# A non-local layer and a graph layer in one kernel: the first layer moved one query group ahead, and another division of the splits

**Profiler page.** The page is one execution under the profiler, slowest core; times in us unless marked ns, Lnnn a source line. Parts: engine busy times, 40 slices in busy tenths (PEclk is TensorE's granted clock), DMA queues, the critical chain, the costliest instruction groups (busy, mean ns, idle before and its releaser), DMA issues.

```text
span 5831.7 us, 131827 instructions
## 1 busy us (share of the span) xinstructions
PE 5114.1 (88%) x54528; PEld 3005.2 (52%) x54528; DVE 4677.3 (80%) x8033; ACT 3370.8 (58%) x5057; POOL 3359.9 (58%) x2951
## 2 busy tenths in 40 slices
PE   5777999779997799978999689996999969999799
PEld 2333555436554455644555355563555625555466
DVE  8876888678886798857888688885888858898676
ACT  4554666546665466654666456664566645666455
POOL 3453666646666466664666556664566745667433
PEclk8987999889998899978999799996999969999899
DMA  0000000000000000000000000000000000000000
GB/s 20 8 8 1 5 7 7 9 1 5 7 7 8 2 5 6 9 6 2 5 7 9 6 2 7 7 9 3 2 7 7 9 3 2 3 3 4 2 5 5
DMA packets 17188, 34.26 MB, mean 6 GB/s; under 512 B 3600, under 2 KB 4304, under 8 KB 16592
## 3 DMA queue, kind: packets, MB, share of 16 engines
q1 hardware_dynamic: 16592, 25.85, 1.7%
HBM read 17.45 MB, written 8.39 MB: 4 GB/s over the span
## 4 chain that ended last, share of the span: by engine, by line
PE 59%; DVE 27%; POOL 6%; issue 5%; ACT 2%; SPq 0%; POOLq 0%; DMA 0%; ACTq 0%; DVEq 0%
PE acc_ps L394 15%; DVE max_part L1171 11%; DVE w_rest L1202 7%; PE row_ps L346 7%; PE row_ps L343 6%; PE row_ps L347 6%; PE col_ps L370 6%; PE col_ps L371 6%; PE col_ps L367 4%; POOL w_rest L940 3%; PE acc_ps L398 2%; PE acc_ps L397 2%; DVE neg_max L1176 1%; PE proj_ps L496 1%; DVE max_cols L1192 1%
## 5 line engine op out<-in xcount | busy, mean ns | idle before, releaser
L940 POOL TENSOR_TENSOR w_rest<-w_exp 128x512 f16<-128x512 f32 x2560 | 2953.6, 1165 | 1920.9 <-ACT w_exp L728 1833.0
L1171 DVE TENSOR_REDUCE max_part<-row_ps 128x1 f32<-128x512 f32 x4096 | 2757.4, 685 | 955.9 <-PE row_ps L347 534.8
L728 ACT ACTIVATE w_exp<-col_ps,scales 128x512 f32<-128x512 f32 x2048 | 1408.7, 688 | 1275.0 <-PE col_ps L371 1214.5
L394 PE MATMUL acc_ps<-v,w_exp 128*128 128x65 f16 (+1 forms) x14336 | 1741.5, 209 | 310.2 <-POOL w_rest L940 217.2
L728 ACT ACTIVATE w_exp<-col_ps,scales_now 128x512 f32<-128x512 f32 x2048 | 1406.1, 687 | 786.0 <-PE col_ps L367 782.3
L394 PEld LDWEIGHTS acc_ps<-v,w_exp 128*128 128x128 bf16 x14336 | 1247.9, 100 | 993.1 <-POOL w_rest L940 301.1
L394 PE MATMUL acc_ps<-v,w_rest 128*128 128x65 f16 (+1 forms) x14336 | 1726.4, 208 | 0.0
L394 PEld LDWEIGHTS acc_ps<-v,w_rest 128*128 128x128 f16 x14336 | 1214.8, 100 | 414.7 <-issue 36.5
L1202 DVE TENSOR_TENSOR w_rest<-w_exp 128x512 f16<-128x512 f32 x1536 | 1283.4, 836 | 61.0 <-ACT w_exp L728 61.0
L343 PE MATMUL row_ps<-k,q 96*128 96x512 f16 x2048 | 807.9, 395 | 151.3 <-DVE max_part L1171 131.8
L346 PE MATMUL row_ps<-k1a,q1a 128*128 128x512 f16 x2048 | 827.0, 404 | 105.2 <-DVE max_part L1171 96.0
(11 more groups left out here) (163 smaller groups left out, 4876.5 us busy)
## 6 DMA issues: line engine op xcount, KB each, us to landing
x_sb<-x_dram SPq DMA_DIRECT2D x128, 128.0 KB, 2.8
out_dram<-out_sb SPq DMA_DIRECT2D x64, 128.0 KB, 2.3
w_stat<-wstat_dram SPq DMA_DIRECT2D x1, 192.0 KB, 2.5
w_proj<-weights_dram SPq DMA_DIRECT2D x1, 144.0 KB, 2.7
bank<-bank_dram SPq DMA_DIRECT2D x1, 128.0 KB, 2.1
g_bias<-g_bias_dram SPq DMA_DIRECT2D x1, 64.0 KB, 2.3
ident<-ident_dram SPq DMA_DIRECT2D x1, 64.0 KB, 2.4
w_out<-out_w_dram SPq DMA_DIRECT2D x1, 32.0 KB, 2.1
```

Of the source, the lines that this page charges most:

```text
L394: mm = pe.matmul(at, part, values, start=False, stop=last, skip_group_check=True)
L728: act.activation(w_exp[layer][:, t % PER, :], col_bank_of(layer, t, two_cols(b, layer, g)), ACT.Exp, scale=by).then_inc(exp_ready[layer], 1)
L940: pool.tensor_tensor(w_rest[layer][:, c, :], w_exp[layer][:, c, :], upper(exp_upper[layer], c, 0, GROUP), ALU.subtract)\
L1171: v.tensor_reduce(max_part[layer][:, i, kt:kt + 1], row_bank_of(layer, i, two), AX_X, ALU.max)\
```

**Timings so far.**

| what | value |
|---|---|
| time, median of 3 runs (lowest to highest) | 5827.05 us (5826.37 to 5839.29) |
| the profiled execution: time, span | 5833.52 us, 5831.7 us |
| PE (TensorE matmul) busy | 5114.1 us, 88% |
| DVE (VectorE) busy | 4677.3 us, 80% |
| ACT (ScalarE) busy | 3370.8 us, 58% |
| POOL (GpSimd) busy | 3359.9 us, 58% |
| chain that ended last, by engine | PE 59%, DVE 27%, POOL 6%, issue 5%, ACT 2% |

**Computes.**

```python
# layer 0
g_x, theta_x, phi_x = conv1x1(x, g_w, g_b), conv1x1(x, theta_w, theta_b), conv1x1(x, phi_w, phi_b)   # 32 channels
f = jnp.einsum('bcn,bcm->bnm', theta_x, phi_x)
y = jnp.einsum('bnm,bcm->bcn', softmax(f, axis=-1), g_x)
f1 = jnp.einsum('bcn,ck->bnk', phi_x, mb)                    # bank of 256 columns
y1 = jnp.einsum('bnk,ck->bcn', softmax(f1 * 32 ** -0.5, axis=-1), mb)
x1 = conv1x1(y, W_w, W_b) + x + conv1x1(y1, Wz1_w, Wz1_b)
# layer 1
f = jnp.einsum('bic,bcj->bij', x1^T, x1)                     # 4096 x 4096 an image
out = einsum('bij,bjc->bic', softmax(f, axis=-1), x1^T @ weight)^T + x1
```

**Patch.** Layer 0 of image b+1 now runs one query group ahead of layer 1 of image b: a pair slot has layer 1's group s and layer 0's group s+1, for s = 0 to 6. The last slot, the stage between and the first slot of an image are gone. In their place stand `graph_last` (layer 1's last group alone, with all the inputs and first row maxima of layer 0 of the image after next beside it) and `graph_fill` (layer 0's first group of that image alone, with all the inputs and first row maxima of layer 1 beside it). In both, the side work is dealt out over the steps, a little after each. Layer 0 of image 0 has eight solo slots, in which GpSimd takes three of the four splits of a key group and VectorE one; before, they took two each. Further: the scales are in three buffers in place of copies; the image's peak over partitions goes through a transpose on TensorE and a reduction on VectorE in place of a GpSimd all-reduce; ScalarE copies x1 into the output tile, to which VectorE adds layer 1's sums. In the diff, the functions that are removed are left out; ScalarE's and VectorE's parts follow the same order as those shown.

```diff
-    POOL_CHUNKS = {"solo": ((0, 2), (0, 2)), "pair": ((0, 2, 3), (0, 2)), "edge": ((0, 2, 3), (0, 2, 3))}
+    POOL_CHUNKS = {"solo": ((0, 2, 3), (0, 2)), "pair": ((0, 2, 3), (0, 2)), "edge": ((0, 2, 3), (0, 2, 3))}
+
+    ROWS0_AT, ROWS1_AT, VALUES0_AT, FILL_TAIL = 6, 2, 6, 6
...
-        x1_full = sb("x1_full", [P, GROUP], F32)
+        x1_full = sb("x1_full", [P, 2, GROUP], F32)
...
-            return b == B - 1 if layer == 1 else b == 0 and g < NG - 1
+            return b == B - 1 if layer == 1 else b == 0 or g == 0
...
+            def rows0(e, r, two_rows=True):
+
+                kt, i = divmod(r, PER)
+                if i == 0:
+                    keys0_wait(e, kt)
+                if r == 0 and e > 0:
+                    pe.wait_ge(row_free[1], tile0(e - 1, 1, 0) + 2)
+                    pe.wait_ge(row_free[0], tile0(e, 0, 0) + 2)
+                    pe.sem_inc(y_seen, 1)
+                row_tile(e, 0, 0, kt, i, two_rows)
...
+            def fill0(e, u):
+
+                kt, c = divmod(u, PER)
+                if c == 0 and kt < NK:
+                    project_image(e, kt)
+                if u >= VALUES0_AT and (u - VALUES0_AT) % PER == 0 and u < VALUES0_AT + NC:
+                    project_values(0, e, (u - VALUES0_AT) // PER)
+                if u >= ROWS0_AT:
+                    rows0(e, u - ROWS0_AT)
...
                 for kt in range(NK - 1):
                     for c in range(PER):
                         step(1, b, s, kt, c, False)
-                        step(0, e, s - 1, kt, c, False)
+                        step(0, e, s + 1, kt, c, False)
...
+            def graph_last(b, e, f):
 
                 g = NG - 1
...
+                for u in range(NC + FILL_TAIL):
+                    kt, c = divmod(u, PER)
+                    if b is not None and u < NC - PER:
+                        step(1, b, g, kt, c, False)
+                    elif b is not None and u < NC:
+                        end_step(1, b, g, u - NC + PER, False, None)
+                    if u == 2:
+                        if b is not None:
+                            turn_rows(0, e, g, max_rows_ready[1], group_no(b, g) + 1)
+                        else:
+                            turn_rows(0, e, g, peak_all_ready, f + 1)
+                    if u == 4:
+                        project_out(e, g)
+                    if u == 7 and b is not None:
+                        turn_rows(1, b, g - 1, yt_free[0], group_no(e, g) + 2)
+                    if f is not None:
+                        fill0(f, u)
+                if f is not None:
+                    for k in range(PER + BC):
+                        if k == PER and b is not None:
+                            pe.wait_ge(exp_ready[1], tile0(e, 1, 0))
+                        if b is not None:
+                            first_end(0, f, k, k < BC,
+                                      lambda: turn_maxima_0(f, 0, yt_free[1], group_no(b, g) + 1))
+                        else:
+                            first_end(0, f, k, k < BC,
+                                      lambda: turn_maxima_0(f, 0, yt_free[0], group_no(e, g) + 2))
+
+            def graph_fill(b, e, f):
+
+                two_rows = f is None
+
+                def beside(u):
+                    if u >= ROWS1_AT and u < ROWS1_AT + NC:
+                        rows1(e, u - ROWS1_AT, two_rows)
+                    if u % PER == 3 and u < NC:
+                        project_values(1, e, u // PER)
+                    if u == 7 and b is not None:
+                        if f is not None:
+                            turn_rows(1, b, NG - 1, bank_max_ready, group_no(f, 0) + 1)
+                        else:
+                            turn_rows(1, b, NG - 1, yt_free[1], group_no(b, NG - 1) + 1)
+
+                for u in range(NC + BC):
+                    kt, c = divmod(u, PER)
+                    if f is not None and u < NC - PER:
+                        step(0, f, 0, kt, c, False)
+                    elif f is not None:
+                        if b is not None:
+                            end_step(0, f, 0, u - NC + PER, False,
+                                     lambda: turn_maxima_0(f, 1, yt_free[1], group_no(e, 0) + 1))
+                        else:
+                            end_step(0, f, 0, u - NC + PER, False,
+                                     lambda: turn_maxima_0(f, 1, bank_max_ready, group_no(f, 0) + 1))
...
+                    beside(u)
                 for k in range(PER):
...
+            for g in range(NG):
+                solo_slot_0(0, g)
+            graph_last(None, 0, 1)
+            graph_fill(None, 0, 1)
             for b in range(B - 1):
...
+                for s in range(NG - 1):
                     pair_slot(b, b + 1, s)
...
+                f = b + 2 if b + 2 < B else None
+                graph_last(b, b + 1, f)
+                graph_fill(b, b + 1, f)
             for g in range(NG):
...
+                solo_slot_1(B - 1, g)
+            turn_rows(1, B - 1, NG - 1, yt_free[1], group_no(B, 0))
 
...
+            def residual(b, g):
+
+                cols = bass.ds(g * GROUP, GROUP)
+                if g == 0:
+                    act.wait_ge(out_stored, (group_no(b, 0) + 1) * 16)
+                act.wait_ge(x1_ready, group_no(b, g) + 2)
+                act.activation(out_sb[:, cols], x1[0:C, cols], ACT.Copy).then_inc(residual_ready, 1)
 
...
+            def graph_last(b, e, f):
                 g = NG - 1
+                pool.wait_ge(bank_split_ready[0], group_no(f or B, 0))
+                if b is not None:
+                    clear_max_rows(b, g - 1)
+                    pool.wait_ge(q1b_cleared, group_no(b, g) + NG)
                 for kt in range(NK):
...
+                    if b is not None:
+                        for c in POOL_CHUNKS["edge"][1]:
+                            split(b, 1, g, kt, c)
+                        pool.wait_ge(split_ready[1][3], group_no(b, g) * NK + kt + 1)
+                    if f is not None:
+                        stack0_lo(f, kt)
+                        pool.wait_ge(stack0_ready, group_no(f, kt) + 2)
+                if b is not None:
+                    clear_max_rows(b, g)
+                    pool.wait_ge(q1b_cleared, group_no(b, g) + NG + 1)
+                x1_lo(e, 0)
+                x1_lo(e, 1)
+                pool.wait_ge(x1_lo_ready, group_no(e, 1) + 2)
...
+            def graph_fill(e, f):
                 for kt in range(NK):
...
+                    if f is not None:
+                        for c in POOL_CHUNKS["edge"][0]:
+                            split(f, 0, 0, kt, c)
+                        pool.wait_ge(split_ready[0][3], group_no(f, 0) * NK + kt + 1)
+                    if kt + 2 < NK:
+                        x1_lo(e, kt + 2)
+                        pool.wait_ge(x1_lo_ready, group_no(e, kt + 2) + 2)
+                if f is not None:
+                    split_bank(f, 0)
...
+            def peak_of_image(b):
+                v.wait_ge(peak_psum_ready, b + 1)
+                v.tensor_reduce(peak_all[:, :], turn_ps[:, 0:P], AX_X, ALU.max).then_inc(peak_all_ready, 1)
...
                 if layer == 0:
                     v.tensor_copy(y_t[:, :], turn_ps[0:C, :]).then_inc(yt_free[0], 1)
                 else:
-                    if g == 0:
-                        v.wait_ge(out_stored, (group_no(b, 0) + 1) * 16)
-                    v.tensor_tensor(out_sb[:, cols], turn_ps[0:C, :], x1[0:C, cols], ALU.add)\
+                    v.wait_ge(residual_ready, group_no(b, g) + 1)
+                    v.tensor_tensor(out_sb[:, cols], turn_ps[0:C, :], out_sb[:, cols], ALU.add)\
                         .then_inc(yt_free[1], 1)
...
+            def fill0(e, u):
+
+                kt, c = divmod(u, PER)
+                if u == 0:
+                    scale_bias(e)
+                    image_lo(e, 0)
+                if c == 0 and kt + 1 < NK:
+                    image_lo(e, kt + 1)
+                if u > VALUES0_AT and (u - VALUES0_AT) % PER == 1 and u <= VALUES0_AT + NC:
+                    values(e, 0, (u - VALUES0_AT) // PER)
+                if u >= ROWS0_AT:
+                    rows0(e, u - ROWS0_AT)
...
+                for u in range(NC + BC):
+                    kt, c = divmod(u, PER)
+                    if f is not None and u < NC - PER:
+                        step(0, f, 0, kt, c, False, "edge")
+                    elif f is not None:
+                        end_step(0, f, 0, u - NC + PER, False, "edge")
+                    beside(u)
                 for k in range(PER):
...
```

More of the change, by code:

```diff
@@ L307, in _ @@
                 sp.dma_start(dst, src).then_inc(weights_loaded, 16)
-            for g in range(NG - 2):
+            load_next(0, 0)
+            load_next(0, 1)
+            load_next_last(0)
+            for g in range(2, NG - 1):
                 load_next(0, g)
-            load_next_last(0)
-            load_next(0, NG - 2)
-            with sp.Fori(0, B - 2) as b:
```

(204 more changed lines are left out.)

474 lines of the change are left out of this document (143 added, 331 removed).

**Estimate beforehand.** It took changes of image as chains of waits with no engine at its peak, pair slots as TensorE-bound, solo slots as VectorE-limited. Terms -192, -20, -28 and +21 sum to -219, giving 5608 us; predicted 5610, between 5530 and 5705.

**After the run.** Slower: a run takes 1.2% more time than it did.

The changed kernel takes 5898.98 us (median of 4 runs, 5894.8 to 5900.29), beside 5829.42 us for the kernel before on the same chip: a ratio of 1.0115, with a 95% interval of 1.0098 to 1.0133. It is 1.15% slower, clear of the noise; the forecast was 5610 us. The profiled execution took 5899.47 us, its span is 5897.7 us.

The account below looks back on a forecast made before the run.

Parts of the forecast that it names:

- six changes of image: Between images: moving the work under two stages saves 32 us each time, six times, -192 us.
- the change of image 0: At image 0, where the fill has no layer 1 group beside it: a gain of 20 us.
- the solo slots: VectorE is the limit; moving half its splits to GpSimd gives 4 us a slot, seven times, -28 us.
- the pair slots: Bound by TensorE, they keep their work but lose the light slot: +3 us, seven times, +21 us.
- 200 us at a change of image become 168: Last slot, stage between and first slot, 200 us of engine waits, become two stages of 168 us.
- `graph_last` 83: Layer 1's last group with side work: 83 us, with GpSimd's splits in one chain with the inputs.
- `graph_fill` 85: Layer 0's first group with side work: 85 us, bound by VectorE at near nine tenths.
- that likeness: In `graph_last`, splits on GpSimd stand in one chain with the inputs, as in the old first slot; hence 83 us.
- 126 us on VectorE: At a change of image VectorE keeps its 126 us: some 50 in `graph_last`, 76 in `graph_fill`.
- the way to the other side: In both new stages, side work holds up attention: 100 us or more each, kernel 5860 us; slower given 0.05.
- the light pair slot: The pair slot in which layer 1 made no maxima ahead; losing it costs 3 us a stage.

**Why the prediction was wrong.**

The prediction gave 5610 us (5530 to 5705); measured were 5898.98 us, 1.15% above the kernel before. Its sum was -192 us for six changes of image, -20 for the change of image 0, -28 for the solo slots and +21 for the pair slots. In the two profiled executions the six changes gave -35.6 us, the start with image 0 -31.2 in place of -48, the end -6.4, and the pair slots cost 139.2.

**Main cause.** In `graph_last`, GpSimd's program puts the subtraction for the low part of the next image's keys (k) in front of the next key group's first split (the subtraction that makes the second 16-bit part of exp). It waits for ScalarE's copy of k; that copy stands in ScalarE's program behind two exps, which wait for TensorE's logits; and TensorE waits for the split. This is a ring that every key group goes round once, in 12 to 14 us; in the one read, GpSimd is idle for 3.7 us before k and TensorE for 3.6 us before the split. The stage takes 101 to 104 us. With only that order changed, so that the first split goes ahead of the two subtractions, the stage took 64.4 to 67.5 us, the wait for k fell from 23.1 to 3.6 us in a stage, and the kernel took 5700.28 us, 199 us less and 2.1% below the kernel before.

**The two new stages.** It was argued that 200 us at a change of image become 168: `graph_last` 83, since its splits share GpSimd with the inputs as in the old first slot, `graph_fill` 85, bound by VectorE. They became 194 to 198. The step that failed is that likeness. The old first slot had the same order on GpSimd, but its ScalarE copied k behind one exp of the next key group: GpSimd waited 0.67 us for k, and a key group took 9.0 us. In `graph_last` ScalarE copies k behind two such exps, 6.8 us after TensorE had ended the projection for it; GpSimd waited 3.7 us, and a key group took 14.0 us. That ScalarE's place for k makes the difference is read from the code and the two traces, and no run changed it alone; a part is the lower granted clock, 0.62 in that key group of `graph_last` and 1.00 in that of the old first slot. To change GpSimd's order was enough to break the ring: a key group then took 8.2 us. The work per engine, 126 us on VectorE, was near what was measured (117 us: 39.04 + 78.06), but a sum of busy times says nothing of a ring. The prediction named as the way to the other side that the side work could hold the attention group up at every step, with 100 us or more for each stage; the 5% that it gave to a slower kernel was too little. `graph_fill` was a VectorE stage as said: 93 us, and 86 to 91 us with GpSimd's order changed there too; that kernel took 5658.47 us. With both orders changed a change of image took 153 to 158 us, so the 168 could be had, but not in the order written.

The Trainium skill, Perfetto Trace Analysis, section Optimization Strategy, says that the same gap coming again and again on the engine that should be full can mean too few buffers. The trace has such a gap, up to 3.6 us of TensorE in each of eight key groups, 25.4 us in a stage, but here it was the order on another engine: no buffer was added when the gap went.

**The pair slots.** They were to lose 3 us a stage; they lost 19.9. One term was too small and another was missed; both are read from the traces, and no run tests them. The 3 us were for the light pair slot. It was the one without layer 1's row logits, 61 to 62 us; now it is the one without layer 0's, which need half the matmuls, and it takes 69.0 us: +7. The missed term is the first pair slot, which grew from about 73 to 85 to 88 us, since layer 1's start-up (last row maxima, their turning, first exps) now stands alone behind `graph_fill`: in the trace, 9.4 us from the copy of layer 0's sums, which ends at 1277.6, to the first pair slot's sums on TensorE at 1287.0:

```profile
1276.75 0.34 PE row_ps L341
...
1286.97 0.77 PE acc_ps L389 x6
```

Before, the start-up of layer 0 lay between the last steps of layer 1.

**The solo slots.** Three of four splits on GpSimd were to give 4 us a slot. They gave nothing: from the first group's sums to the seventh's 256.2 us before, 257.7 us after. VectorE was on the chain, with its maxima and splits at 24% each of that stretch's chain before, but with half its splits gone the chain went over GpSimd's two adjoining splits (2.2 us), TensorE and exp, and took as long; the granted clock there is 0.87 after and 0.92 before. With two splits on GpSimd put back alone in the changed kernel the slots took as long (293.0 us from the first group's sums to the eighth's, and 292.5), though that kernel took 5923.87 us, 25 us more; that lies in later stages, and why is open.

**What was right, and what hid the loss.** At the start, the change of image 0 gained 30 us (20 forecast). And the change took out a cost to which the prediction gave no term: 13.2 to 14.1 us for each image around GpSimd's reduction over partitions, on the path of the splits. With the reduction left out of the kernel before, that kernel took 5720.87 us, 105 us less, of which 11 came at the change of image 0; so the 30 us there are in part luck. So the new order, without that gift, would have cost about 66 + 105 = 171 us; this sum is argued, as the reduction was not put back into the changed kernel. The gift counts on the other side too: the kernel with both orders changed is at 5658.47 us, inside the range of the prediction and 167 us below the kernel before, but only 62 us below the kernel before without the reduction.

**What to carry to other kernels.**

When side work is dealt out beside a running loop, follow it engine by engine in program order, and ask of each instruction that waits what stands behind it in its queue: a wait for a thing made in the same round, in front of work that the loop needs, can tie all engines into one ring, however idle each of them is. How late that thing comes decides: the same order on GpSimd cost the old first slot 0.67 us in a key group, and `graph_last` 3.7. Put the loop's own work first and let the side work trail by a round. No engine near its full share in a stage, with each waiting for the next in a circle, is the mark of it in the table of waits; in `graph_last` TensorE was busy for 69% at a low clock, and the others for less than half.

**What the runs showed of the hardware.**

GpSimd's reduction over partitions, 0.38 us of work, stood between two gaps in which GpSimd has no work on record: 6.0 to 6.2 us ahead of it and 6.7 to 7.5 us behind it, in each of the eight last slots, and taking it out gave 105 us. In both gaps two MODIFY_POOL_CONFIG instructions of under 0.1 us are on record, 5.5 to 5.7 us ahead of the reduction and at its end; in the kernel before they stand at these eight reductions and at the start of the program alone:

```profile
L952 POOLq MODIFY_POOL_CONFIG  x16: 11/14/16, 429.4 to 5439.2; - x16
L940 POOLq MODIFY_POOL_CONFIG  x16: 82/83/83, 435.3 to 5445.2; - x16
```

The Trainium skill, GPSIMD Engine Reference, section Instruction dispatch, says that the first call to a freshly loaded kernel costs about 6 us more with no visible instruction; the trace agrees in the size of the first gap, 5.5 to 5.7 us from MODIFY_POOL_CONFIG to the reduction. The second gap, at the return to an ordinary subtraction, is longer, 6.7 to 7.5 us. So here the cost came at every change between the two kinds of instruction, and both ways. That code is loaded in the gaps, no run here shows.

TensorE's 512-column matmuls take 0.43 us on the chain behind such a wait for the split in `graph_last` (granted clock 0.50 from 1134.40 to 1138.50, the lower of its two levels, 1.2 GHz), and 0.22 to 0.29 us in a key group with GpSimd's order changed (granted clock 1.00, the upper level, 2.4 GHz). The granted clock of the stage rose from 0.69 to 0.97, with no instruction of TensorE's program changed; what went were its waits for GpSimd's split, 25.4 us in the stage and 1.0 us with the order changed.
